# Two residuals by TensorE, one projection behind another, and weight pieces in other steps

### What is the reference?

```python
x = x + attn(layernorm(x))              # RWKV: k, v, r from x mixed with the token before; wkv scan; W_output
x = x + xattn(layernorm(x), ctx, ctx)   # recurrence over the 128 tokens:
    # r = decay * r + k * v; retained = q * r; inp = retained @ Wi.T + bi
    # gate = sigmoid(inp @ Wg.T + bg)
    # state = tanh((gate * state + (1 - gate) * inp) @ A.T + inp @ Bm.T); out = state @ Wo.T + bo
x = x + ffn(layernorm(x))
    # w -> ternary: clip(round(w / mean|w|), -1, 1) * mean|w|; rows of x to 8 bits by max|x|
    # down(silu(gate(x)) * up(x)), the hidden rows to 8 bits again
```

### Which lines change?

- First chunk: `residual_x` multiplies x by the identity into the bank that `att_out` adds to; `residual1` goes, statistics and norm read the bank, and VectorE adds the bias (`first_residual_bias`) where GpSimd did at step 9.
- Last chunk: `residual_state` puts x2 + bo into the bank of the state's projection at step 112; `residual2` goes, statistics and centring read the bank; `copy_state` copies it later. The quantised x is transposed into another bank.
- Third chunk: `evac_hq`, the second `hidden_T`, `down` and `residual3` go from the last steps to behind `state_out` of the last chunk.
- `scale_max` goes in all chunks: a constant column in `xc3` takes its place, and constants are folded into others.
- The second chunk's first norm goes from GpSimd to ScalarE; `mix_weights_now(1)` and the second `square_ctx` change places.
- Sums, clips, ternary pieces, one fill and the gate matmuls of the first two chunks stand at other steps.

```diff
-SUM_AT = [1, 2, 4, 6, 7, 8, 9, 10, 11, 12, 13]
+SUM_AT = [0, 1, 2, 7, 8, 9, 10, 11, 12, 13, 14]
-CLIP_AT = [19, 20, 21, 21, 23, 23, 24, 25, 27, 28, 30, 31, 32, 34, 38, 43, 47, 47, 55, 56, 57, 57, 58, 58]
-TERNARY_AT = [20, 21, 22, 23, 24, 25, 26, 27, 29, 30, 32, 33, 37, 38, 41, 44, 50, 51, 56, 57, 58, 59, 60, 61]
+CLIP_AT = [19, 20, 21, 21, 23, 23, 24, 25, 27, 28, 30, 31, 32, 38, 39, 44, 47, 47, 55, 56, 57, 57, 58, 58]
+TERNARY_AT = [20, 21, 22, 23, 24, 25, 26, 27, 29, 30, 32, 33, 37, 39, 41, 45, 50, 51, 56, 57, 58, 59, 60, 61]
-FILL_AHEAD = [1, 2, 1, 2]
+FILL_AHEAD = [1, 2, 4, 2] + [1, 2, 1, 2] * 3
...
+            def norm1_second():
+                n, p = SECOND.n, SECOND.p
+                act.wait_ge(ld_x[SECOND.c], 16)
+                act.wait_ge(s_nmean, 1)
+                act.activation(x_second[0:n], xin[0:n, SECOND.c, :], ACT.Identity, bias=nmean[p][0:n, 0:1])\
+                    .then_inc(s_centred, 1)
...
             def stats2(s):
-                wait(dve, s_x2, s.c + 1)
-                stats(s, 1, x2[s.p][0:s.n])
+                if s is FIRST:
+                    dve.wait_ge(pe_att, 1)
+                    stats(s, 1, ps_x[0:s.n, 0:D])
...
+            def first_residual_bias():
+                dve.wait_ge(ld_bo, 16)
+                dve.wait_ge(pe_att, 1)
+                dve.tensor_tensor(x2bo[0:FIRST.n, FIRST.c], ps_x[0:FIRST.n, 0:D], bo[0:FIRST.n], ALU.add).then_inc(s_x2bo, 1)
...
+            def copy_state(s):
+                dve.tensor_copy(x3[s.p][0:s.n], ps_f[0:s.n, 0:D]).then_inc(s_x3, 1)
...
-            def scale_max(s):
-                n, p = s.n, s.p
                 wait(dve, s_am3, s.c + 1)
-                dve.tensor_scalar(amd[p][0:n], am3[p][0:n], 1.0 / 127.0, TINY, ALU.mult, ALU.max).then_inc(s_amd, 1)
...
-                (residual2, LAST), (stats3, LAST), (centre3, dve, LAST), (absmax3, LAST), (scale_max, LAST), (invert_max, LAST),
-                (scale_x, LAST), (quantise_x, LAST), (clamped_max, LAST), (hidden_last, LAST, 0),
+                (stats3, LAST), (centre3, dve, LAST), (absmax3, LAST), (invert_max, LAST),
+                (scale_x, LAST), (quantise_x, LAST), (clamped_max, LAST), (residual3, CHUNKS[-2]), (copy_state, LAST), (hidden_last, LAST, 0),
...
+            def residual_x(s):
+                wait(pe, s_kvr[0], s.c + 1)
+                pe.matmul(ps_x[0:s.n, 0:D], ident[0:s.n, 0:s.n], xin[0:s.n, s.c, :], start=True, stop=False)
...
+            def residual_state(s):
+                wait(pe, s_x2bo, s.c + 1)
+                wait(pe, s_xqT, s.c)
+                pe.matmul(ps_f[0:s.n, 0:D], ident[0:s.n, 0:s.n], x2bo[0:s.n, s.c], start=True, stop=False)
...
             post = [
-                (0, state_out, 0), (1, state_out, 1), (10, xq_T), (13, gate_up, 0), (14, gate_up, 1),
+                (0, state_out, 0), (1, state_out, 1), (10, xq_T), (14, gate_up, 0), (17, gate_up, 1),
...
             late = [
-                (18, gate_up, 2), (19, gate_up, 3), (29, hidden_T, 0), (30, hidden_T, 1), (30, down, 0),
-                (31, down, 1),
+                (18, gate_up, 2), (19, gate_up, 3), (30, hidden_T, 0),
...
-                + [(keep_warm, 8 * WARM_N), (att_out, FIRST, 0), (att_out, FIRST, 1),
+                + [(residual_x, FIRST), (keep_warm, 4 * WARM_N), (att_out, FIRST, 0), (att_out, FIRST, 1),
...
-                (state_out, LAST, 0), (state_out, LAST, 1), (keep_warm, 12 * WARM_N, ps_rec[0]), (xq_T, LAST),
+                (state_out, LAST, 0), (state_out, LAST, 1), (hidden_T, CHUNKS[-2], 1), (down, CHUNKS[-2], 0),
+                (down, CHUNKS[-2], 1), (keep_warm, 7 * WARM_N, ps_rec[0]), (xq_T, LAST),
```

More of the change, by code:

```diff
@@ L76 @@
 GROUPS = T // GROUP
-FILL_AHEAD = [1, 2, 1, 2]
+FILL_AHEAD = [1, 2, 4, 2] + [1, 2, 1, 2] * 3
 KEEP_AFTER = [7, 8, 9, 7] + [7, 7, 9, 7] * 2 + [7, 7, 7, 7]
 def fill_step(j):
-    return GROUP * j - FILL_AHEAD[j % 4]
+    return GROUP * j - FILL_AHEAD[j]
 def keep_step(j):
@@ L218, in decoder_layer @@
         x2bo = sb("x2bo", [P, NCH, D])
-        xn1, x2, xn2, x3, xc3, ot = (pair(sb, n, [P, D]) for n in ("xn1", "x2", "xn2", "x3", "xc3", "ot"))
+        xn1, x2, xn2, x3, ot = (pair(sb, n, [P, D]) for n in ("xn1", "x2", "xn2", "x3", "ot"))
+        xc3 = pair(sb, "xc3", [P, D + 1])
+        x_second = sb("x_second", [P, D])
         st, mv, ve, rs = ([pair(sb, f"{n}{k}", [P, w]) for k in range(3)]
@@ L231, in decoder_layer @@
         xqm, xqT = pair(sb, "xqm", [P, D], F16), pair(sb, "xqT", [P, H, P], BF16)
-        am3, amd, amc, ramc, qs, sgh, hsc = (
-            pair(sb, n, [P, 1]) for n in ("am3", "amd", "amc", "ramc", "qs", "sgh", "hsc"))
+        am3, nmean, amc, ramc, qs, sgh, hsc = (
+            pair(sb, n, [P, 1]) for n in ("am3", "nmean", "amc", "ramc", "qs", "sgh", "hsc"))
         th = pair(sb, "th", [P, UW])
@@ L254, in decoder_layer @@
         s_sgh, s_hsc, s_dq = sems("s_sgh", "s_hsc", "s_dq")
-        s_amd, s_hcap = sems("s_amd", "s_hcap")
+        s_hcap = sem("s_hcap")
+        s_nmean, s_centred = sems("s_nmean", "s_centred")
         s_ab, s_prep, s_ahi, s_alo = sems("s_ab", "s_prep", "s_ahi", "s_alo")
@@ L333, in hidden_bank, with xq_bank @@
             return (*ps_gu, ps_a, ps_x)[u] if s is LAST else ps_gu[u % 2]
+        def xq_bank(s):
+            return ps_rec[LAST.p] if s is LAST else ps_f
         def quarter(t, q):
@@ L391, in norm2 @@
         def norm2(eng, s):
-            normalise(eng, s, 1, x2[s.p][0:s.n], xn2[s.p][0:s.n])
+            normalise(eng, s, 1, ps_x[0:s.n, 0:D] if s is FIRST else x2[s.p][0:s.n], xn2[s.p][0:s.n])
         def gated_inp(eng, s):
@@ L401, in centre3 @@
             wait(eng, s_norm[2], norm_at(s, "mean"))
-            eng.tensor_scalar(xc3[s.p][0:s.n], x3[s.p][0:s.n], mv[2][s.p][0:s.n, 0:1], None, ALU.subtract)\
+            src = ps_f[0:s.n, 0:D] if s is LAST else x3[s.p][0:s.n]
+            eng.tensor_scalar(xc3[s.p][0:s.n, 0:D], src, mv[2][s.p][0:s.n, 0:1], None, ALU.subtract)\
                 .then_inc(s_xn[2], 1)
@@ L458, in _ @@
             pool.memset(amh[:, UNITS:], TINY)
+            for i in range(2):
+                pool.memset(xc3[i][:, D:], TINY)
             for k in SETS:
@@ L477, in rstd, with negated_mean @@
                 wait(pool, s_norm[k], norm_at(s, "mean"))
-                pool.tensor_tensor(ve[k][s.p][0:n], mv[k][s.p][0:n, 1:2], eps[0:n], ALU.add).then_inc(s_norm[k], 1)
+                if k == 2:
+                    pool.tensor_scalar(ve[k][s.p][0:n], mv[k][s.p][0:n, 1:2], LN_EPS, (Q_MIN / 127.0) ** 2, ALU.add, ALU.mult)\
+                        .then_inc(s_norm[k], 1)
+                else:
+                    pool.tensor_tensor(ve[k][s.p][0:n], mv[k][s.p][0:n, 1:2], eps[0:n], ALU.add).then_inc(s_norm[k], 1)
                 wait(pool, s_norm[k], norm_at(s, "eps"))
                 pool.tensor_tensor(rs[k][s.p][0:n], ve[k][s.p][0:n], nhalf[0:n], ALU.pow).then_inc(s_norm[k], 1)
+            def negated_mean(s):
+                wait(pool, s_norm[0], norm_at(s, "mean"))
+                pool.tensor_scalar(nmean[s.p][0:s.n], mv[0][s.p][0:s.n, 0:1], -1.0, 0.0, ALU.mult, ALU.add)\
+                    .then_inc(s_nmean, 1)
             def gate_scales(s):
@@ L550, in residual_bias @@
             def residual_bias(s):
-                if s.c == 0:
-                    pool.wait_ge(ld_bo, 16)
-                wait(pool, s_x2, s.c + 1)
+                wait(pool, s_x2, s.c)
                 pool.tensor_tensor(x2bo[0:s.n, s.c], x2[s.p][0:s.n], bo[0:s.n], ALU.add).then_inc(s_x2bo, 1)
@@ L562, in _ @@
             run(None, start=[
-                (rstd, FIRST, 0), (retention_decay,), (mix_weights_before, 0), (rstd, SECOND, 0), (norm1, pool, SECOND),
+                (rstd, FIRST, 0), (mix_weights_before, 0), (retention_decay,), (rstd, SECOND, 0), (negated_mean, SECOND),
                 (numerator, pool, FIRST), (gate_y, FIRST),
@@ L577, in _ @@
                 late=[(5, on_pool(centre3)), (6, rstd, 2), (9, gate_scales), (28, down_scale)],
-                once=[(9, residual_bias, FIRST)]
-                + weight_pieces(ternary, TERNARY_AT),
+                once=weight_pieces(ternary, TERNARY_AT),
                 end=[(rstd, LAST, 2), (gate_scales, LAST), (down_scale, LAST)])
@@ L606, in mix_weights_now @@
                 last.then_inc(s_w_now[i], 1)
+            def norm1_second():
[4 more added lines that the diff above has]
+                    .then_inc(s_centred, 1)
+                act.wait_ge(s_centred, 1)
+                act.wait_ge(s_norm[0], norm_at(SECOND, "root"))
+                act.activation(xn1[p][0:n], x_second[0:n], ACT.Copy, scale=rs[0][p][0:n, 0:1]).then_inc(s_xn[0], 1)
             def denominator(s):
@@ L702, in quantise_x @@
                 wait(act, s_qs, s.c + 1)
-                act.activation(xqm[s.p][0:s.n], xc3[s.p][0:s.n], ACT.Identity, scale=qs[s.p][0:s.n, 0:1],
+                act.activation(xqm[s.p][0:s.n], xc3[s.p][0:s.n, 0:D], ACT.Identity, scale=qs[s.p][0:s.n, 0:1],
```

(88 more changed lines are left out.)

### What did one profiled run look like?

One profiled execution on the slowest core, in us unless ns is written; L12 is line 12 of the kernel. 1 busy time (PEld: TensorE's weight loads), 2 busy tenths in 40 slices (PEclk: granted clock), 3 DMA queues, 4 the chain that ended last, 5 costly groups with the idle time before them and its releaser, 6 DMA issues.

```text
span 166.8 us, 5729 instructions; the slowest of 8 cores (166.2 to 166.8 us)
## 1 busy us (share of the span) xinstructions
PE 152.2 (91%) x2251; PEld 119.0 (71%) x2251; DVE 126.7 (76%) x534; ACT 82.5 (49%) x299; POOL 58.9 (35%) x142
## 2 busy tenths in 40 slices
PE   0499769999999999999999999999999999999883
PEld 0396346887788979968999998769976666566441
DVE  5679585789886689999987999796765467764493
ACT  3565722866377776665444763323362433136241
POOL 3743490442355557852172843130203100000300
PEclk9999999999999999999999999999999999999999
DMA  3999980000000000000000000000000000000000
GB/s 58 269 297 364 316 302 5 2 6 0 4 0 6 4 0 4 2 4 0 4 2 4 4 0 4 31 4 2 4 4 0 6 31 4 0 6 31 0 0 31
DMA packets 3338, 7.57 MB, mean 45 GB/s; under 512 B 496, under 2 KB 1648, under 8 KB 2928
## 3 DMA queue, kind: packets, MB, share of 16 engines
q1 hardware_dynamic: 3312, 7.22, 14.0%
HBM read 6.69 MB, written 0.52 MB: 43 GB/s over the span
## 4 chain that ended last, share of the span: by engine, by line
PE 66%; DVE 22%; ACT 4%; issue 3%; DMA 2%; POOL 1%; DVEq 0%; ACTq 0%; POOLq 0%
PE ps_rec L1173 18%; PE ps_rec L1194 13%; PE ps_rec L1199 8%; PE ps_a L1252 6%; PE ps_x L1212 5%; PE ps_rec L1302 4%; DVE rec L982 3%; PE ps_gu L1344 3%; PE ps_f L1218 2%; DVE gs_hi L801 2%; DVE gs_lo L805 2%; PE ps_x L1384 2%; DMA xin<-in_x 2%; DVE pseg L962 2%; DVE st L909 1%
## 5 line engine op out<-in xcount | busy, mean ns | idle before, releaser
L1173 PE MATMUL ps_rec<-warm 128*128 128x376 f16 (+1 forms) x243 | 66.2, 347 | 0.0
L598 ACT ACTIVATE ps_ring<-ps_rec 128x8 f32<-128x8 f32 x127 | 20.6, 162 | 59.4 <-PE ps_rec L1199 56.0
L1194 PEld LDWEIGHTS ps_rec<-gs_hi,a_hi 128*128 128x128 f16 x508 | 31.6, 96 | 18.4 <-DVE gs_hi L801 15.0
L1194 PE MATMUL ps_rec<-gs_hi,a_hi 128*128 128x4 f16 x508 | 42.7, 169 | 0.9 <-DVE gs_hi L801 0.7
L1194 PE MATMUL ps_rec<-gs_hi,a_lo 128*128 128x4 f16 x508 | 41.3, 167 | 0.0
L801 DVE SCALAR_TENSOR_TENSOR gs_hi<-tau,ps_ring 128x8 f16<-128x8 f32 x127 | 21.2, 167 | 19.4 <-ACT ps_ring L598 17.8
L1194 PEld LDWEIGHTS ps_rec<-gs_hi,a_lo 128*128 128x128 f16 x508 | 32.7, 97 | 0.0
L1199 PE MATMUL ps_rec<-gs_lo,a_hi 128*128 128x4 f16 x508 | 32.8, 169 | 0.0
L805 DVE TENSOR_TENSOR_SCAN gs_lo<-ps_ring,gs_hi 128x24 f16<-128x24 f32 x127 | 26.2, 206 | 4.3
L1173 PEld LDWEIGHTS ps_rec<-warm 128*128 128x128 f16 x243 | 20.9, 97 | 8.3
L1199 PEld LDWEIGHTS ps_rec<-gs_lo,a_hi 128*128 128x128 f16 x508 | 21.3, 97 | 0.0
(11 more groups left out here) (201 smaller groups left out, 280.8 us busy)
## 6 DMA issues: line engine op xcount, KB each, us to landing
w_in<-in_gate SPq DMA_DIRECT2D x1, 1024.0 KB, 9.7
w_in<-in_up SPq DMA_DIRECT2D x1, 1024.0 KB, 12.0
w_in<-in_down SPq DMA_DIRECT2D x1, 1024.0 KB, 14.9
xin<-in_x SPq DMA_DIRECT2D x4, 128.0 KB, 10.0
cin<-in_ctx SPq DMA_DIRECT2D x1, 512.0 KB, 6.9
out<-ot SPq DMA_DIRECT2D x4, 128.0 KB, 1.7
wk<-in_wk SPq DMA_DIRECT2D x1, 256.0 KB, 4.5
wv<-in_wv SPq DMA_DIRECT2D x1, 256.0 KB, 4.9
```

What stands on the lines that cost most here:

```text
L598: act.activation(state, halves(ps_rec[s.p], s)[:, :, k * B:(k + 1) * B], ACT.Tanh, scale=1.0 / PRE_SCALE).then_inc(s_state, 1)
L1173: pe.matmul(spare[:, 0:w], warm[:, 0:P], warm[:, 0:w], start=not add, stop=True, skip_group_check=add)
L1194: pe.matmul(out(m), w[:, k2, m * P:(m + 1) * P], gs_hi[q][:, :, k2, 2], start=False, stop=False, skip_group_check=True)
```

### How fast was the old version?

| | us |
|---|---|
| median of three runs | 168.92 (168.69 to 169.03) |
| the profiled execution | 168.64, span 166.8 |
| tanh of the first step, of the last | starts 27.88, 151.82 |
| from one tanh to the next, most steps | 0.96 |
| VectorE idle before the norm of the first chunk's x2 (line 385), for the root | 0.95 |
| 12 warming matmuls behind the last state's projection | 2.75 |
| VectorE, ScalarE, GpSimd busy | 126.7, 82.5, 58.9 |
| TensorE busy, fillers among it | 152.2, 66.2 |

### Did it help?

New time over old: 0.9928, so faster.

| | before | after |
|---|---|---|
| median, us | 168.92 | 167.74 |
| range of 20 executions | 168.67 to 169.22 | 166.75 to 168.69 |
| ratio of the executions, 95% interval | | 0.9928, 0.9915 to 0.9940 |
| profiled execution: span of the slowest core | 166.8 | 166.9 |
| profiled execution: spans of the other cores | 166.2 to 166.7 | 164.5 to 165.0 |

The account below looks back on a forecast made before the run. One chain of 128 state steps, 0.96 us each, was taken to bound the kernel. Savings of 0.46 + 0.36 + 0.24 + 0.46 + 0.6 = 2.1, plus 0.2 from moved clips and gates, gave 2.3: 166.6 us, between 165.8 and 167.5.

Parts of the forecast that it names:

- 1.36 for all steps: Steps between tanh: 0.36 from a moved sum, 0.24 from a fill, 0.46 from the last two; small extras elsewhere.
- The step that failed first: Tail, TensorE: transposition, two projection halves and seven warming matmuls before the last x's transposition take back an estimated 0.2.
- the 0.7 that the tail gained ahead of it: Tail: quantised x ready some 0.6 sooner without queued projection and residual add; one small operation less gives 0.1.
- The 0.2 expected from taking another projection out of TensorE's queue: Tail after the last tanh: removing the queued projection together with the 0.42 add readies x some 0.6 sooner.
- about 0.5 was forecast: Tail behind the last tanh: gains of 0.6 and 0.1, less 0.2 for TensorE's queue; 0.6 with 0.1 from other steps.
- The second: Lead-in: residual add before the second norm (0.42) and its gap (0.04) go, saving 0.46.
- The rival of the forecast: Steps: moved sums, clips and gate matmuls lengthen ten others by 0.36 each, 3.6 against 2.3, ending at 170.2; slower 0.04.

### Why the direction was right and the size wrong

**The main cause of the measured gain is the recurrence itself.** From the first to the last tanh every core takes 1.5 us less (123.94 to 124.06 before, 122.39 to 122.50 after). It has four parts; the first and the third were measured by runs of their own, the others are read from the traces before and after. Moving weight sums and one fill to other steps, done alone in the kernel before, gave 0.5 (168.21 against 168.72, and the same in the traces). Moving the third chunk's projection out of the last two steps took them from 2.38 to 1.92. Taking the first chunk's bias add off GpSimd removed a step of 1.30: moved from step 9 to step 12 in the kernel before, it let that step fall to 0.96 and the whole recurrence shrink by 0.3. The rest, 0.2 in sum, is in steps around clips and gate matmuls: steps of 1.46 and 1.14 went, one of 1.11 and some of 1.04 came. The forecast had 1.36 for all steps. That this is near the 1.5 measured is in part luck: the 0.3 of the bias add was not in it, and the moved sums and small pieces gave 0.2 less than it had for them.

**The step that failed first: TensorE's queue was to take back only 0.2 of the 0.7 that the tail gained ahead of it.** It took 0.47. The forecast had named what now stands ahead of the last transposition, a transposition, two halves of a projection and seven fillers, but its 0.2 was an estimate without a layout in time. On a core whose last tanh began at 149.54, TensorE took the quantised x at 153.94, when the fillers were through; with the 0.41 that passed in the kernel before, it could have gone at 153.47. With four fillers instead of seven the stretch from the last tanh to the copy of that x fell from 4.71 to 4.26, with the clock at full speed throughout. The gain ahead of the queue was also smaller than forecast: the quantised x began 3.34 after the last tanh's end instead of 3.86, 0.52 sooner and not 0.7. That is 0.46 for the removed residual add with its gap and 0.19 for the removed small operation, less 0.13, since the centring, reading PSUM, took 0.48 instead of 0.35. The 0.2 expected from taking another projection out of TensorE's queue did not come: the state's projection began 0.41 after the last tanh's start in both kernels, so that queue had cost nothing. So the tail gave 0.06 where about 0.5 was forecast.

**The second: 0.46 in the lead-in, as though the removed add shortened every core's way to the first tanh.** The first tanh came 0.14 earlier in the mean of seven cores and 2.0 later on the eighth. Three things took the difference.

- The norm that reads PSUM costs 0.13 more. From the start of yT, VectorE's last product ahead of the output projection, to ScalarE's copy of inp, which the first step needs, 6.79 to 6.84 passed before and 6.46 to 6.52 after on six cores: 0.33, not 0.46.
- yT itself began 0.17 later in the mean of the seven cores (16.57 against 16.40). Loads that landed otherwise and ScalarE's new norm of the second chunk, which on five of the eight cores waited 0.89 or more for a mean from GpSimd, both stand ahead of it; their shares are not separated.
- ScalarE was not always free. The change put the scaling of W_value (0.90 us) between eight weight sums, which wait for the gate weights, and the copy of inp. In the kernel before, ScalarE was idle for 0.90 to 2.52 ahead of that copy on all eight cores of the profile, with the gate weights there at 17.4 to 18.5; after, for 0.53 at most and on five cores not at all. On three of these five the copy was not yet late, on one it was late by 0.2, and on the one whose gate weights landed at 21.02 it came 7.89 after yT, 1.4 late, and the first tanh at 29.53. Of this 1.4 the scaling is 0.7; the other half is the late load, which would have held this core back in any case.

The forecast put the moved scaling at nothing; the rows it shows are all of a single core of the kernel before, on which the load landed at 17.52 and ScalarE had 2.52 to spare.

**Why this weighs more than its mean.** The metric is the slowest of eight cores. The middle core gained 1.8 (166.6 to 164.8), the slowest 1.4 (166.9 to 165.5). With the scaling of W_value moved ahead of the sums the two lay 0.2 apart instead of 0.7. Over all executions the slowest core lay 1.0 or more above the middle one in 9 of 25 with the scaling behind the sums, and in 1 of 17 with it ahead. With the scaling early and four fillers instead of seven together the kernel took 166.17 against 168.80 before, and the slowest core's span was 164.4 against 167.0, 2.6 less. The change alone had 1.4 of this, so the two places hold 1.2, about what was missing (2.3 forecast, 1.2 measured). No profile caught a late load with the scaling ahead, so the 0.7 on a late core is worked out from the trace and not measured; and of the executions that were not profiled, only the spans are known, not when their loads landed.

**The rival of the forecast,** pieces moved between steps that lengthen others, did not come: the new long steps after are 1.11 and some of 1.04. A rival that the traces of after suggested, the second chunk's norm on ScalarE, gave nothing back: with it on GpSimd again, and W_value's scaling early, the kernel took 167.49, against 167.19 with the scaling early alone.

**Open.** The time exceeds the slowest core's span by 1.8 in most executions, but by 2.1 to 2.7 in eight of the twenty of the kernel after, and the trace has nothing of that part. By it the median fell by 1.2 where the slowest span fell by 1.4 (against spans of the kernel before that were taken beside the experiments). In the kernel with four fillers alone the excess was 1.8 each time, and part of its 0.9 against the kernel after may be that; with the scaling early alone it was over 2.0 in four of five executions, so that kernel's median says less than its spans. Why the gate weights land before 19.5 on nearly all cores and at 20 or 21 on a single one of some executions was not tried either.

### What carries over to other kernels?

- Slack in an engine's list behind a load is to be read on every core. Where the metric is the slowest core, put work that does not need that load ahead of the wait for it, not behind it: here ScalarE idled 3.4 to 4.5 us ahead of the load and had at most 0.5 to spare behind it.
- Whoever moves work behind the last step lays out the queue of the engine that takes the next critical instruction, fillers included; fillers that once filled a gap become the critical path when the gap fills with work.
- An operation that goes because its operand is added in PSUM saves its own time, less what its readers pay for reading PSUM.

### What did the runs show of the hardware that was not expected?

A scan of VectorE with two inputs in SBUF (128x264) takes 0.68 alone and 1.07 when it starts 0.22 after an add on GpSimd that takes 0.73. The eight cores of a trace agree: 1.07 to 1.09 with the add beside it, 0.68 with the add three steps later. The Trainium skill, "SBUF — State Buffer", section "Who interferes with whom", says that a VectorE instruction with two SBUF inputs contends with a GpSimd instruction that reads SBUF. The same section of the Trainium skill calls the port pair that the two engines share an exclusive lock. By that rule, with the durations of this trace, the scan would wait for the add's end at 36.48 and run to 37.16; it ended at 37.04. The trace agrees to 0.12, and GpSimd's spans are rough.

VectorE's fp32 operation with one tensor and scalars on 128x256 takes 0.41 and 0.35 from SBUF (the norm, the centring) and 0.54 and 0.48 from PSUM: 0.13 more each time; the statistics take 0.43 from either. The Trainium skill, "VectorE: DVE Perf Modes", section "Why PSUM operands drop a tier", says that an fp32 operation with an operand in PSUM is held to the single rate, since the double one needs both SBUF read ports. An estimate from that page's clock of 0.96 GHz, 256 elements at one a cycle instead of two, is 0.13 more, and the trace agrees.
